# Sparse MoE kernel: expert tiles of 128 rows replaced by pairs of 64-row halves

### Which function is being tuned?

```python
x = x + gnn(_layernorm(x), adj, Wq, Wk)        # cosine attention over a sparse adjacency, 3327 tokens, width 128
# then the mixture of experts on z = _layernorm(x); 64 experts, top 2, hidden width 256
logits = z @ Wr + br
topk_logits, topk_idx = jax.lax.top_k(logits, 2)
gates = jax.nn.softmax(topk_logits, axis=1)
combine = jnp.zeros((T, E)).at[jnp.arange(T)[:, None], topk_idx].add(gates)
for e in range(E):
    h = jax.nn.relu(z @ W1[e] + b1[e])
    out = out + combine[:, e:e + 1] * (h @ W2[e] + b2[e])
x = x + out
```

### What does the change do?

Each expert's rows are padded to a multiple of 64 instead of 128, and two such halves, in general of two experts, fill the 128 rows of a pair. There are at most 166 halves, so 83 pairs. In the first layer the rows are now the stationary operand and the weights (256 columns) the moving one, so the hidden values come out with the tokens on the partitions. The first half goes to output partitions 0 to 63 and the second to 64 to 127. ScalarE copies the hidden values out, TensorE transposes them in two pieces, VectorE adds the bias and applies the ReLU in four pieces of 128x64, and the second layer is four matmuls, two for each half. The first half's weights are read in place; VectorE copies W1 of the second half and ScalarE W2. TensorE, ScalarE, VectorE and SyncE read four table entries for every two pairs. Each pair has two loads of 64 rows and one scatter. The table has 256 entries of each kind, and so is built in two groups of 128.

```diff
-CAP = NPAD + P
+H = P // 2
+CAP = NPAD + H
-FTILES = (2 * N_TOK + N_EXP * (P - 1)) // P
+HALVES = (2 * N_TOK + N_EXP * (H - 1)) // H
+FPAIRS = -(-HALVES // 2)
...
+    for s in range(2):
+        sp.dma_start(xg[H * s:H * s + H, c, :], xs[ds(groups[c // 2 % 2][2 * (c % 2) + s], H), :])\
+          .then_inc(xg_s[c], 16)
...
-    for h in range(2):
-        last = mm(hp[c % 2][h][:, 0:P], w1s[:, c % 2, P * h:P * h + P], xt[:, c % 2, :], start=True, stop=True)
+    mm(hp[c % 2][0:H, 0:HID], xt[:, c % 2, 0:H], w1_sb[:, ds(first * W1C, HID)],
+       start=True, stop=True, skip_group_check=True)
+    mm(hp[c % 2][H:P, 0:HID], xt[:, c % 2, H:P], w1b[:, c % 2, :],
+       start=True, stop=True, skip_group_check=True).then_inc(hp_s, 1)
+
+def transpose_hidden(it, c):
+    for h in range(2):
+        last = nc.tensor.transpose(htp[c % 2][:, P * h:P * h + P], hc[:, c % 2, h, :], id32[:, :])
...
     for h in range(2):
-        last = mm(yp[c % 2][:, 0:D], ht[:, c % 2, h, :], w2_sb[:, ds(e * HID + P * h, P)],
-                  start=(h == 0), stop=(h == 1))
+        mm(yp[c % 2][0:H, 0:D], ht[:, c % 2, h, 0:H], w2_sb[:, ds(first * HID + P * h, P)],
+           start=(h == 0), stop=(h == 1), skip_group_check=True)
+        last = mm(yp[c % 2][H:P, 0:D], ht[:, c % 2, h, H:P], w2b[:, c % 4, P * h:P * h + P],
+                  start=(h == 0), stop=(h == 1), skip_group_check=True)
...
+    for c in range(n):
+        if c % 2 == 0:
+            g = (c // 2 + 1) % 2
+            groups[g] = load_entries(pe, expert_regs[4 * g:], it * (2 * RING) + (2 * c + 4), N_EXP - 1)
+        transpose_pair(c + 3); transpose_hidden(c + 1); hidden(c + 2); results(c)      # written out by turns
...
-    A(ht[:, c % 2, 0, :], hp[c % 2][0][:, 0:P], ACT.Relu, bias=w1s[:, c % 2, HID:HID + 1])
+    A(hc[:, c % 2, :, :], hp[c % 2][:, 0:HID].rearrange("p (h n) -> p h n", h=2), ACT.Copy)
+    A(w2b[:, c % 4, :], w2_sb[:, ds(second * HID, HID)], ACT.Copy)
...
-    V.tensor_copy(w1s[:, c % 2, :], w1_sb[:, ds(e * W1C, W1C)])
-    V.tensor_scalar(ht[:, c % 2, 1, :], hp[c % 2][1][:, 0:P], w1s[:, c % 2, HID + 1:HID + 2], 0.0, ALU.add, ALU.max)
+    V.tensor_copy(w1b[:, c % 2, :], w1_sb[:, ds(second * W1C, HID)])
+    for s in range(2):
+        for h in range(2):
+            last = V.tensor_scalar(ht[:, c % 2, h, H * s:H * s + H],
+                                   htp[c % 2][:, P * h + H * s:P * h + H * s + H],
+                                   w1_sb[:, ds(experts[s] * W1C + (HID + h), 1)], 0.0, ALU.add, ALU.max)
```

More of the change, by code:

```diff
@@ L28 @@
 PAIRS = TILES // 2
-CAP = NPAD + P
+H = P // 2
+CAP = NPAD + H
 ROW = D + 2
-FTILES = (2 * N_TOK + N_EXP * (P - 1)) // P
+HALVES = (2 * N_TOK + N_EXP * (H - 1)) // H
+FPAIRS = -(-HALVES // 2)
 RING = 12
-TURNS = FTILES // RING
-REST = FTILES - TURNS * RING
+TURNS = FPAIRS // RING
+REST = FPAIRS - TURNS * RING
 XS_ROWS = N_EXP * CAP
@@ L124, in gnn_moe_program @@
         padx = sb("padx", [P, TILES], fp32)
-        srow = sb("srow", [P, 1], fp32)
-        sback = sb("sback", [P, 1], fp32)
+        srow = sb("srow", [P, 2], fp32)
+        sback = sb("sback", [P, 2], fp32)
         m_half = sb("m_half", [P, 4], fp32)
@@ L154, in gnn_moe_program @@
         gf = g_sb[:, :, :, :].rearrange("p a t d -> p (a t d)")
[L155 to L158, removed]
+        ntf, cin, cex, ends, last_row = (gf[:, n * N_EXP:(n + 1) * N_EXP] for n in range(5))
+        cnti, nti = (gf[:, n * N_EXP:(n + 1) * N_EXP].bitcast(i32) for n in (5, 6))
+        inds = [[p32[:, g, n * N_EXP:(n + 1) * N_EXP] for n in range(3)] for g in range(2)]
+        tv = sb("tv", [P, 2, 4], fp32)
+        table = plo[0:1, 0:2, :].rearrange("o s n -> o (s n)").bitcast(i32)
         combt = gf[0:N_EXP, 0:4 * P].rearrange("p (s u n) -> p s u n", s=2, u=2)
@@ L163, in gnn_moe_program @@
         xt = p32f[:, 0:2 * P].rearrange("p (s n) -> p s n", s=2)
-        w1s = p32f[:, 2 * P:2 * P + 2 * W1C].rearrange("p (s n) -> p s n", s=2)
-        ht = p32f[:, 6 * P + 4:10 * P + 4].rearrange("p (s h n) -> p s h n", s=2, h=2)
+        hc = p32f[:, 2 * P:6 * P].rearrange("p (s h n) -> p s h n", s=2, h=2)
+        ht = p32f[:, 6 * P:10 * P].rearrange("p (s h n) -> p s h n", s=2, h=2)
+        w1b = p32f[:, 10 * P:14 * P].rearrange("p (s n) -> p s n", s=2)
+        w2b = phi[:, :, :].rearrange("p r n -> p (r n)").bitcast(fp32).rearrange("p (s n) -> p s n", s=4)
         rings = big[:, 5 * NPAD:]
@@ L189, in gnn_moe_program @@
         xtp = [score[0], score[1]]
-        hp = [[accf[0], accf[1]], [spare[:, :], score[3][:, :]]]
+        hp = [accf[0], accf[1]]
+        htp = [spare[:, :], score[3][:, :]]
         yp = [score[2], route]
@@ L265, in gnn_moe_program @@
         xt_s = sem("tile_transposed_copied")
-        w1s_s = sem("w1_picked")
+        w1b_s = sem("w1_of_second_half_picked")
+        w2b_s = sem("w2_of_second_half_picked")
         hp_s = sem("hidden_made")
-        h0_s = sem("hidden0_activated")
-        h1_s = sem("hidden1_activated")
+        hc_s = sem("hidden_copied")
+        htp_s = sem("hidden_transposed")
+        relu_s = sem("hidden_activated")
         yp_s = sem("results_made")
@@ L294, in at_once, with expert_pairs @@
             eng.wait_ge(const_s, 1)
-        def expert_tiles(eng, turn):
+        def expert_pairs(eng, turn):
             turn(0, RING)
@@ L323, in setup_rounds, with entry_registers, held_entries, load_entries @@
                         stage(i - lag)
-        def entry_registers(eng, name, n=RING):
+        def entry_registers(eng, name, n):
             return [eng.alloc_register(f"{name}{c}") for c in range(n)]
-        def load_entries(eng, regs, col, n, top):
-            eng.load(regs[:n], table[0:1, ds(col, n)])
-            return [eng.snap(r, min_val=0, max_val=top) for r in regs[:n]]
+        def held_entries(eng, regs, top):
+            return [eng.snap(r, min_val=0, max_val=top) for r in regs[:4]]
+        def load_entries(eng, regs, col, top):
+            eng.load(regs[:4], table[0:1, ds(col, 4)])
+            return held_entries(eng, regs, top)
         block = ctx.enter_context(nc.Block())
@@ L346, in _ @@
             sp.wait_ge(const_s, 1)
-            sp.dma_start(xs.rearrange("(e r) d -> r e d", r=CAP)[0:P],
-                         padrow[:, None, :].to_broadcast([P, N_EXP, ROW]))\
+            sp.dma_start(xs.rearrange("(e r) d -> r e d", r=CAP)[0:H],
+                         padrow[0:H, None, :].to_broadcast([H, N_EXP, ROW]))\
               .then_inc(padw_s, 16)
@@ L385, in _ @@
             sp.wait_ge(tab_s, 1)
-            row_regs = entry_registers(sp, "row")
-            first = load_entries(sp, row_regs, P, 4, XS_ROWS - P)
+            row_regs = entry_registers(sp, "row", 8)
+            groups = [load_entries(sp, row_regs, 2 * P, XS_ROWS - H), None]
             for c in range(2):
@@ L391, in load_turn @@
             def load_turn(it, n):
[L392 to L405, removed]
+                for c in range(n):
+                    if c % 2 == 0 and not (isinstance(it, int) and it * RING + c == 0):
+                        groups[c // 2 % 2] = load_entries(sp, row_regs[4 * (c // 2 % 2):],
+                                                          it * (2 * RING) + (2 * P + 2 * c), XS_ROWS - H)
+                    wait_scattered(sp, it, c)
+                    for s in range(2):
+                        sp.dma_start(xg[H * s:H * s + H, c, :], xs[ds(groups[c // 2 % 2][2 * (c % 2) + s], H), :])\
+                          .then_inc(xg_s[c], 16)
+            expert_pairs(sp, load_turn)
+            sp.wait_ge(relu_s, FPAIRS + 2)
+            sp.wait_ge(w1b_s, FPAIRS)
             sp.wait_ge(ypad_s, 32)
@@ L726, in _ @@
             stay_awake(*idle, 30)
[L728 to L731, removed]
+            for g in range(2):
+                pe.wait_ge(tv_s, g + 1)
+                for c in range(2):
+                    last = mm(score[1][0:1, P * (2 * c + g):P * (2 * c + g) + P], tv[:, g, c:c + 1], id32[:, :],
+                              start=True, stop=True)
+                last.then_inc(tr_s, 1)
@@ L732, in _, with transpose_pair, hidden @@
             stay_awake(*idle, 48)
-            def transpose_tile(it, c):
-                pe.wait_ge(xg_s[c], it * 16 + 16)
+            def transpose_pair(it, c):
+                pe.wait_ge(xg_s[c], it * 32 + 32)
                 pe.wait_ge(xt_s, it * RING + (c + 1))
                 nc.tensor.transpose(xtp[c % 2][:, 0:P], xg[:, c, 0:D], id32[:, :]).then_inc(xtp_s, 1)
-            def hidden(it, c):
+            def hidden(it, c, first):
                 pe.wait_ge(xt_s, it * RING + (c + 3))
-                pe.wait_ge(w1s_s, it * RING + (c + 1))
-                pe.wait_ge(h0_s, it * RING + (c + 1))
-                pe.wait_ge(h1_s, it * RING + (c + 1))
-                for h in range(2):
-                    last = mm(hp[c % 2][h][:, 0:P], w1s[:, c % 2, P * h:P * h + P], xt[:, c % 2, :],
-                              start=True, stop=True)
```

(152 more changed lines are left out.)

17 lines of the change are left out of this document (5 added, 12 removed).

### What does the profiler show before the change?

One profiled execution on the slowest core, in us unless ns is written; L12 is line 12 of the kernel. 1 busy time (PEld: TensorE's weight loads), 2 busy tenths in 40 slices (PEclk: granted clock), 3 DMA queues, 4 the chain that ended last, 5 costly groups with the idle time before them and its releaser, 6 DMA issues.

```text
span 528.2 us, 16859 instructions
## 1 busy us (share of the span) xinstructions
PE 477.3 (90%) x5319; PEld 432.0 (82%) x5320; DVE 395.5 (75%) x1050; ACT 338.8 (64%) x802; POOL 286.7 (54%) x345
## 2 busy tenths in 40 slices
PE   6766799999999999999999999888999999999980
PEld 4544699999999999999999999767888887988850
DVE  3796668899999999999999997764555555555527
ACT  3797776666667666666666766206777667777730
POOL 6896103364372552734627337243777777777750
PEclk9998899999999999999999999999999999999995
DMA  8990576855837549436265348413333333322118
GB/s 340 221 167 2 223 269 217 314 165 207 297 141 270 199 170 332 154 146 235 74 243 165 123 171 368 142 31 87 93 88 88 85 94 85 84 51 53 40 39 348
DMA packets 38867, 87.43 MB, mean 166 GB/s; under 512 B 6623, under 2 KB 30016, under 8 KB 34100
## 3 DMA queue, kind: packets, MB, share of 16 engines
q1 hardware_dynamic: 32980, 79.89, 46.6%
q0 software_dynamic: 5344, 6.91, 4.1%
q10 hardware_dynamic: 512, 0.23, 0.2%
HBM read 74.14 MB, written 16.96 MB: 172 GB/s over the span
## 4 chain that ended last, share of the span: by engine, by line
PE 65%; DVE 15%; issue 9%; POOL 6%; DMA 3%; ACT 1%; DVEq 0%; POOLq 0%; SPq 0%; ACTq 0%
PE score L631 16%; PE acc L649 6%; PE acc L653 6%; PE acc L651 5%; PE acc L746 5%; PE score L628 5%; PE score L758 5%; PE route L758 5%; PE spare L746 3%; PE score L738 3%; DVE plo L1020 3%; DVE big L959 2%; PE score L746 2%; POOL w_sb L468 2%; DVE w_sb L994 1%
## 5 line engine op out<-in xcount | busy, mean ns | idle before, releaser
L631 PE MATMUL score<-big 128*128 (+1 forms) x1014 | 158.7, 274 | 0.0
L864 ACT ACTIVATE p<-score 128x512 f32<-128x512 f32 x169 | 101.0, 598 | 73.2 <-PE score L631 54.5
L551 POOL DMA_INDIRECT yt<-big x115 | 112.2, 976 | 43.5 <-ACT big L913 23.6
L1020 DVE TENSOR_TENSOR plo<-p,phi 128x512 f16<-128x512 f32 x169 | 120.4, 719 | 16.3 <-ACT phi L865 13.7
L649 PE MATMUL acc<-fx,phi 128*128 128x129 f16 x676 | 124.4, 219 | 1.6 <-DVE plo L1020 1.6
L653 PE MATMUL acc<-fx,plo 128*128 128x129 f16 x676 | 124.8, 222 | 0.0
L651 PE MATMUL acc<-fx,phi 128*128 128x128 f16 x676 | 124.2, 219 | 0.0
L865 ACT ACTIVATE phi<-score 128x512 f16<-128x512 f32 x169 | 100.5, 594 | 0.0
L628 PE MATMUL score<-idm,big 128*128 128x128 bf16 x676 | 93.3, 220 | 0.0
L631 PEld LDWEIGHTS score<-big 128*128 128x128 f16 x1014 | 85.6, 98 | 4.0
L517 POOL DMA_INDIRECT xs<-pay,posi x52 | 66.7, 1282 | 25.8 <-DVE posi L1112 13.7
(11 more groups left out here) (155 smaller groups left out, 847.2 us busy)
## 6 DMA issues: line engine op xcount, KB each, us to landing
big<-adj_in SPq DMA_DIRECT2D x26, 1664.0 KB, 7.5
w_sb<-w_in SPq DMA_DIRECT2D x8, 1032.0 KB, 10.0
big<-xs SPq DMA_DIRECT2D x115, 65.0 KB, 1.8
xs<-padrow SPq DMA_DIRECT2D x1, 4160.0 KB, 31.0
big<-w_in SPq DMA_DIRECT2D x1, 3328.0 KB
w_sb<-yt SPq DMA_DIRECT2D x4, 512.0 KB, 5.0
yt<-big POOLq DMA_INDIRECT x115, 2.2
big<-w_in SPq DMA_DIRECT2D x1, 1664.0 KB
```

Of the source, the lines that this page charges most:

```text
L551: pool.indirect_dma_start(out=yt[:, :], out_offset=bass.IndirectOffsetOnAxis(ap=xg[:, c, D:D + 1].bitcast(i32), axis=0), in_=ys[:, c, :], ...
L631: last = mm(o, qk[:, a, cols], qk[:, c, ds(b * 256, 256)], start=False, stop=(n == 2 and j == 1), skip_group_check=True)
L864: A(p32[:, r, :], score[r][:, :], ACT.Exp)
L1020: V.tensor_tensor(plo[:, r, :], p32[:, r, :], phi[:, r, :], ALU.subtract).then_inc(lo_s, 1)
```

### How fast was the old version?

| | |
|---|---|
| median of 3 runs | 530.39 us (529.83 to 532.75) |
| profiled execution | 530.14 us, its span 528.2 us |
| busy over the span | PE 90%, DVE 75%, ACT 64%, POOL 54% |
| first to last result scatter starts (L551) | 363.4 to 509.4 us, 115 scatters |
| one table built: last count to table copied | about 348.9 to 353.1 us |
| busy from 450 to 480 us | PE 27.65, DVE 16.37, ACT 21.68, POOL 22.73 us of 30 |
| granted TensorE clock from 360 to 500 us | 1.00 |

### Did it help?

Run time went up by 1.1%.

| | before | after |
|---|---|---|
| median | 531.57 us (4 runs, beside the changed kernel) | 537.11 us (535.85 to 537.36, 4 runs) |
| profiled execution, its span | 530.14, 528.2 us | 537.36, 535.5 us |
| ratio after / before | | 1.0106, 95% interval 1.0076 to 1.0136 |
| first to last result scatter starts | 363.4 to 509.4 us | 368.3 to 515.8 us |
| from one scatter to the next, mean | 1.281 us (115) | 1.799 us (83) |

The kernel became 1.1% slower. Of the 7.3 us between the two spans, 4.9 had passed when the first result was scattered, 1.5 came in between (147.5 against 146.0 us), and 0.9 behind it. So 32 fewer scatters brought nothing: each pair takes 0.52 us longer than a tile did.

What follows compares the result with a forecast made beforehand. TensorE, ScalarE and VectorE, tied by double buffers, were to bound the expert stage in place of GpSimd: 83 pairs at 1.85 us, 154 us against 147, plus 7; second table group plus 2, b2 term plus 1: 540 us, 80% range 511 to 572.

Steps and rivals of the forecast that it cites:

- Price of a pair: Expert stage: TensorE 1.55 us plus 0.3 for table reads, 1.85 us a pair, for 83 pairs.
- partial overlap of the halves: TensorE's pair: 2.1 us if halves run one after another, about 1.2 if wholly overlapped; 1.55 us expected.
- Table reads: Expert stage: four entries every second pair cost say 0.6 us against 1.09 before, so 0.3 us a pair.
- Three engines sit between 1.75 and 2.0 us a pair: Expert stage: TensorE 1.85 us, ScalarE 1.45 plus reads, VectorE at most 1.7 plus reads, tied by double buffers.
- The stage against 147 us: Expert stage: 83 pairs at 1.85 us take 154 us against 147 for 115 tiles, plus 7.
- The start: Table building: the second table group adds about 2 us.
- The tail: The b2 term, beginning no earlier than the last pairs leave, adds about 1 us.
- The way to the other side: Halves overlap well, reads hide: 1.55 us a pair, stage 129 us, kernel about 515; faster by over 0.5%: chance 0.35.

### Why was the prediction right, and where its terms were off?

The forecast was 540 us, slower, and 537.1 was measured. The outline held: GpSimd stopped setting the pace, and the price of a pair took back the 40 us that 32 fewer scatters could have brought. Below that outline the price of a pair was right in size and wrong in its parts, and that is partly luck.

- **The main cause.** A pair takes 1.80 us from scatter to scatter where a tile took 1.28, so 83 pairs need 147.5 us from the first to the last scatter, and 115 tiles needed 146.0. The largest removable part is the order of VectorE's work. Its W1 copy for two pairs ahead stands behind the four ReLUs and, every second pair, behind a table read, and TensorE's hidden matmul waits for it. With that copy and its read moved ahead of the ReLUs, and the same work done, the kernel took 523.6 us at 1.63 us a pair, and so was faster than the kernel before (530.0 us beside it); with VectorE's reads left out, so that it kept its first table entries, it took 525.8.
- **Price of a pair, 1.85 us predicted, 1.80 measured: right within 3%, partly by luck.** TensorE was put at 1.55 us for a partial overlap of the halves. They overlap wholly, with starts 0.01 us apart, so the work is eleven times the 0.107 us of 128 columns, 1.18 us: three for the transposes, four for the hidden values (two passes of 256 columns), four for the results. The prediction left out the changes between whole-array and column-half instructions, two a pair. In the timeline of the changed kernel they and the halves add about 0.27 us: 0.32 us from the transposes of the hidden values to the hidden matmuls for two passes of 0.107, 0.48 from there to the results for four passes, 0.54 from there to the next transpose for four. That is some 1.45 us. (With the hidden matmuls put ahead of the transposes of the hidden values a pair has four changes, and each such step was 0.14 to 0.16 us longer: that kernel took 538.8 us, and 529.7 with whole-array matmuls.) The shorter of the two alternating steps measured 1.50, and what sets it is another thing: with whole-array matmuls, no change of mode in a pair and the copy moved ahead, the short step was still 1.48 us, the loop from the hidden matmul through ScalarE's copy and the transposes to the next hidden matmul. So 1.55 stood near 1.50 for the wrong reason.
- **Table reads, 0.3 us a pair predicted: the size was right, the mechanism was not.** The prediction took TensorE's stand of 1.09 us before the change for its table read, which the trace of the kernel before bears out (a read of twelve entries, 0.85 us, from 447.2), put four entries at 0.6 us, and added that to each engine's own sum. The read itself is shorter, 0.33 us on TensorE. In the trace of the changed kernel two pairs take 3.67 us through most of the stage, 0.67 more than twice the short step. But that time is the wait for VectorE's late copy. Without ScalarE's reads the kernel took 537.5 us in one run, as with them; with VectorE's copy moved, it took 523.6 with every read in place. Here a read cost much where the instruction behind it was waited for.
- **"Three engines sit between 1.75 and 2.0 us a pair": wrong as a statement on busy time.** From 400 to 450 us, 27 pairs, ScalarE was busy 34.64 us (1.28 a pair) and VectorE 31.42 (1.16); four ReLUs of 128x64 take 0.86 us together, not 1.4. What filled the rest were waits in loops through double buffers: the one through VectorE, and under it one of 1.5 us from the hidden matmul through ScalarE's copy and the transposes to the next hidden matmul.
- **The stage against 147 us: plus 7 predicted, plus 1.5 measured** from first to last scatter, mostly since 82 steps at 1.80 are 147.5 us, not 154.
- **The start: plus 2 predicted, plus 4.9 measured, the term most under-sized.** The term itself, the second table group, was right: counting and building the table took 6.2 us where it took 4.2. Put at nothing was the rest. 0.9 us was there before the count was read, which differs between executions: with the same code ahead of it, the count was read between 348.9 and 349.9 us. From the table to the first scatter it took 12.2 us, not 10.3. In the profiled executions TensorE's first transpose came 0.7 of these 1.9 us later, behind 48 filler matmuls that took 7.08 us at a granted clock of 0.70 from 357 to 360 us, against 5.41 at 1.00 before, and the deeper pipeline took the other 1.2. But the slow fillers are not shown to be the cause: without VectorE's reads, the same start had fillers of 5.42 us at 1.00 and its first transpose at 360.0 instead of 362.2 us, and then a granted clock of 0.50 from 364 to 366 us; its first scatter left at 368.4 us, against 368.3.
- **The tail: plus 1 predicted, plus 0.9 measured.**
- **The way to the other side**, halves overlapping well and reads hidden, was put at 1.55 us a pair and 515 us. The kernel with the copy moved is nearest to it: 1.63 us a pair and 523.6 us.

The Trainium skill's page "TensorEngine Tiling (Array Packing)", section "Key Properties", says that changing the tiling mode drains TensorE; the 0.14 to 0.16 us for each step with a change agree; they were measured in a kernel whose hidden matmuls come before the transposes of the hidden values, with four changes a pair, against the same kernel without halves. The Trainium skill's page "TensorE: Matmul & The Clock Gate", section "Part 3: Packing small matmuls — row/col tiling", has matmuls in different tiles start a few nanoseconds apart; the 0.01 us here agree.

What stays open: with the copy moved, why every second step is 1.57 to 1.60 us and not 1.50 (TensorE's own table read stands at that place, but was not taken away), and what the gap once in 12 pairs is made of, which makes five steps 2.2 to 2.4 us long; two single steps of 3.06 and 2.74 us are not explained either. Nor was the last kernel, with whole-array matmuls and the hidden ones first, followed further: at 529.7 us it is free of changes of mode and still slower than 523.6.

### What carries over to other kernels?

When the number of units falls, price the new unit as loops through its buffers, not as sums for each engine: write down which instruction of which unit waits for which, and divide the length of the loop by the units it spans. A small preparation that another engine will wait for (a weight copy, a table read) belongs ahead of work that is needed later. The name that a profile gives as releaser is a guess between several waits: take that instruction's delay away before believing it. Group TensorE's instructions by tiling mode: a step with a change was 0.10 to 0.16 us longer here, about as much as a matmul pass of 128 columns (0.11) or half again. And where a sum agrees with a measured step, take its terms away one by one: two different causes can give the same 1.5 us.

### What did the runs show of the hardware?

- Two fp32 matmuls in column halves start 0.01 us apart, and the two of 256 columns hand over to the next ones after 0.48 us, where a single one over the whole array takes 0.43.
- A step with a change between whole-array and column-half instructions was 0.14 to 0.16 us longer, four times a pair in one kernel: 538.8 us against 529.7 without the halves. In the order with two changes a pair, the step from two transposes to the hidden matmul was 0.32 us with a change and 0.22 without.
- A read of four table entries kept the queue of its engine for 0.30 us (SyncE) to 0.34 us (VectorE); in the kernel before, twelve entries took 0.85 us (TensorE) and sixteen 1.10 (VectorE). The W1 copy behind VectorE's read started 0.30 to 0.35 us late in most cases; in the changed kernel it then lasted 0.48 to 0.53 us in ten of fourteen cases, 0.29 in the others, and 0.28 without a read ahead of it. The kernel before has copies of 0.48 us with no read ahead of them, so the read is not shown to be what lengthens it.
- A 128x64 fp32 ReLU with bias from PSUM has a mean duration of 0.27 us, but four in a row took 0.86 us, 0.2 us each.
